# Storing the nodes' first relu rows from the first sums stage of a graph kernel, with a map of slots in place of carried columns

**Trace summary.** One profiled execution on the slowest core, in us unless ns is written; L12 is line 12 of the kernel. 1 busy time (PEld: TensorE's weight loads), 2 busy tenths in 40 slices (PEclk: granted clock), 3 DMA queues, 4 the chain that ended last, 5 costly groups with the idle time before them and its releaser, 6 DMA issues. The chain is left out here.

```text
span 4867.8 us, 64505 instructions
## 1 busy us (share of the span) xinstructions
PE 4141.6 (85%) x17636; PEld 2513.8 (52%) x17636; DVE 3786.7 (78%) x6230; ACT 2449.2 (50%) x7096; POOL 2133.0 (44%) x1949
## 2 busy tenths in 40 slices
PE   7699999967777769992488878887999997999997
PEld 4477777755555545551255545554444443444443
DVE  4488888866666659996799979998777775777775
ACT  3355555547777766662366666664333332333332
POOL 2477777745444437761000002323333331566664
PEclk9899999989888889996799989998999998999998
DMA  8777777756666646662576644554323232434342
GB/s 275 249 222 225 224 225 224 225 157 188 176 175 175 175 131 203 205 205 67 146 202 193 196 137 159 173 172 147 86 77 85 77 84 61 114 109 120 109 120 59
DMA packets 591040, 772.94 MB, mean 159 GB/s; under 512 B 72945, under 2 KB 305026, under 8 KB 590686
## 3 DMA queue, kind: packets, MB, share of 16 engines
q1 hardware_dynamic: 528014, 640.01, 43.1%
q0 software_dynamic: 59040, 125.44, 9.2%
q10 hardware_dynamic: 3632, 3.37, 0.2%
HBM read 498.59 MB, written 275.47 MB: 159 GB/s over the span
## 5 line engine op out<-in xcount | busy, mean ns | idle before, releaser
L141 POOL DMA_INDIRECT round_at_src<-x,map_src x392 | 435.7, 1111 | 476.1 <-PE round_ps_t L119 364.9
L133 POOL DMA_INDIRECT second_at_src<-h,of_src_s x196 | 228.2, 1164 | 373.0 <-PE second_ps_s L119 299.7
L141 POOL DMA_INDIRECT scores_at_src<-x,map_src x196 | 273.8, 1397 | 154.0 <-PE scores_ps_s L119 63.6
L154 POOL MEMSET nodes_minus_half<- 128x4 f32 x1 | 0.1, 102 | 667.0 <-POOLq L38 667.0
L1514 POOL TENSOR_TENSOR nodes_rstd<-nodes_shifted,nodes_minus_half 128x4 f32<-128x4 f32 x98 | 135.7, 1384 | 331.0 <-DVE nodes_shifted L1586 331.0
L1776 ACT ACTIVATE round_hid<-round_ps_hid,cols_s 128x512 f32<-128x512 f32 x196 | 124.1, 684 | 309.6 <-PE round_ps_hid L1729 309.6
L1845 DVE TENSOR_TENSOR_SCAN round_total<-round_keep,round_total,round_hid 128x512 f32<-128x512 f32 x192 | 236.1, 1270 | 49.2 <-ACT round_hid L1776 49.2
L133 POOL DMA_INDIRECT first_at_dst<-in_x,of_dst_s x196 | 223.0, 1138 | 59.9 <-issue 59.9
L148 POOL DMA_INDIRECT h<-first_rows,of_goal_s x196 | 200.7, 1024 | 81.4 <-issue 58.8
L133 POOL DMA_INDIRECT first_at_src<-in_x,of_src_s x196 | 192.5, 982 | 71.0 <-issue 59.4
L148 POOL DMA_INDIRECT out<-round_res,of_goal_s x196 | 197.6, 1008 | 56.9 <-issue 56.6
(11 more groups left out here) (386 smaller groups left out, 12957.1 us busy)
## 6 DMA issues: line engine op xcount, KB each, us to landing
x<-first_x SPq DMA_DIRECT2D x196, 256.0 KB
h<-hidden_h POOLq DMA_DIRECT2D x98, 260.0 KB, 4.6
hidden_xT<-in_xT SPq DMA_DIRECT2D x98, 256.0 KB, 4.6
first_xT<-in_xT SPq DMA_DIRECT2D x98, 256.0 KB, 2.9
second_x<-x SPq DMA_DIRECT2D x98, 256.0 KB, 3.4
x<-second_x SPq DMA_DIRECT2D x98, 256.0 KB
scores_x_in<-x SPq DMA_DIRECT2D x98, 256.0 KB
x<-scores_x SPq DMA_DIRECT2D x98, 256.0 KB, 2.5
```

The costliest lines, as they stand in the source:

```text
L133: pool.indirect_dma_start(out=rows[:, u, :], out_offset=None, in_=table, in_offset=bass.IndirectOffsetOnAxis(ap=index[:, QUAD * n + u:QUAD ...
L141: pool.indirect_dma_start(out=rows[:, u, :], out_offset=None, in_=table, in_offset=bass.IndirectOffsetOnAxis(ap=column(QUAD * n + u), axis ...
```

**Starting point.**

- time, median of 3 runs: 4871.87 us (4869.02 to 4874.77)
- profiled execution: 4869.6 us, span 4867.8 us
- PE busy: 4141.6 us (85%)
- DVE busy: 3786.7 us (78%)
- ACT busy: 2449.2 us (50%)
- POOL busy: 2133.0 us (44%)
- HBM read, written: 498.59 MB, 275.47 MB

**Task.**

```python
def _sage_conv(x, src, dst, Wl, bl, Wr, n_nodes):
    agg = jax.ops.segment_sum(x[src], dst, num_segments=n_nodes)
    cnt = jax.ops.segment_sum(jnp.ones((src.shape[0],), x.dtype), dst, num_segments=n_nodes)
    mean = agg / jnp.maximum(cnt, 1.0)[:, None]
    return mean @ Wl.T + bl + x @ Wr.T
h = jax.nn.relu(_sage_conv(x, src, dst, W1l, b1l, W1r, N_NODES))
L0 = _sage_conv(h, src, dst, W2l, b2l, W2r, N_NODES)

x = _layernorm(x + L0)
x = _layernorm(x + L1_gnn(x, edge_index, ...))   # attention over the edges
x = _layernorm(x + L2_gnn(x, edge_attr_128, ...)) # three-layer MLP, own layer norm
x = _layernorm(x + L3_gnn(x, edge_attr_26, ...))  # two rounds of messages and GRU
```

**Modification.** The stage `hidden_nodes` is gone. `sage_first` turns its own relu columns (`hT`) back to rows in the bank `ps_t`, which the turn of `x1` also uses, VectorE copies them to `hid`, and SyncE stores them to `h1`. The rows of the edge groups go as blocks to places behind the nodes' rows. What GpSimd scatters (four indirect transfers for an edge group, as before) is now 8 bytes for a slot into a small table `map`; `sage_second` gathers that table by source and then gathers `h1` by the result, eight indirect transfers for an edge group instead of four. In `sage_first` and in the last node stage the sum of squares comes with ScalarE's square (`sum_squares`, four instructions) and VectorE's reduction is gone. In `sage_second` the turn of `rows` and the product behind it come one half later and behind the second matrix product, and an addition moves from GpSimd to VectorE. In `attend` the scaling of `rows` moves from VectorE to ScalarE; in the first edge round the scan of `count` moves to the end of VectorE's half.

```diff
@@ build
         prepare(nc, g, d)
-        hidden_nodes(nc, g, d)
         sage_first(nc, g, d)
@@ sage_first, SyncE
+                if ok(n := h - 2):
+                    sp.wait_ge(hid_done, n + 1)
+                    sp.dma_start(group_rows(g.h1, n), hid[n % 2][:, :, :]).then_inc(hid_stored[n % 2], 16)
+                if (k := edge_at(h, 5)) is not None:
+                    sp.wait_ge(rows_done, k + 1)
+                    sp.dma_start(slot_rows(g.h1, k, g.kept), rows[k % 2][:, :, :]).then_inc(rows_stored[k % 2], 16)
@@ sage_first, GpSimd
                 if (m := k - 4) >= 0:
-                    pool.wait_ge(rows_done, m + 1)
-                    spread(pool, g.h1, rows[m % 2], g.of_goal, m, g.nodes, scattered[m % 2])
+                    pool.wait_ge(firsts_done, 1)
+                    for u in range(QUAD):
+                        c = QUAD * m + u
+                        pool.indirect_dma_start(out=g.map, out_offset=bass.IndirectOffsetOnAxis(ap=g.of_goal[:, c:c + 1], axis=0),
+                                                in_=g.slot_cols[:, c, :], in_offset=None, bounds_check=g.nodes - 1, oob_is_err=False
+                                                ).then_inc(mapped, 16)
@@ sage_first, TensorE
                 if ok(n := h - 3):
                     pe.wait_ge(x1_done, n + 1)
                     need(pe, x1T_done, n)
+                    need(pe, hid_done, min(h - 1, of))
                     turn_tiles(pe, ps_t, x1[n % 2], g.ident).then_inc(turned, 1)
...
                     pair(ps_v, hT[n % 2], g.w["W2rC"], xT[n % 4], g.centre).then_inc(v_summed, 1)
+                    need(pe, hid_done, n)
+                    need(pe, x1T_done, n - 2 + 1 if n >= 2 else 0)
+                    turn_columns(pe, ps_t, hT[n % 2], g.ident).then_inc(hid_turned, 1)
@@ sage_first, ScalarE
                 if ok(n := h - 1):
                     act.wait_ge(v_done, n + 1)
-                    act.activation(dev.tiles(h, 0), v[n % 2][:, :, :], ACT.Square, scale=ROOT).then_inc(dev.squared[0], 1)
+                    dev.sum_squares(act, h, 0, v[n % 2][:, :, :])
@@ sage_first, VectorE
-                if 1 < h:
...
-                    dve.tensor_reduce(dev.var[h % 2][:, :], dev.square[(h - 1) % 2][:, :, :], mybir.AxisListType.X, ALU.add
-                                      ).then_inc(dev.var_done, 1)
...
                     dve.tensor_tensor(pre[k % 2][:, :, :], in_tiles(ps_h), per_tile(g.row[:, 0, :]), ALU.add).then_inc(pre_done, 1)
+                if ok(n := h - 1):
+                    dve.wait_ge(hid_turned, n + 1)
+                    reusable(dve, hid_stored, n)
+                    dve.tensor_copy(flat3(hid[n % 2]), ps_t[:, :]).then_inc(hid_done, 1)
@@ sage_second, GpSimd
-            for k in range(edges + 4):
+            for k in range(edges + 2):
                 if k < edges:
-                    need(pool, src_turned, k - 2)
                     need(pool, mapped, k - 2)
-                    fetch(pool, at_src[k % 3], g.h1, g.of_src, k, src_rows[k % 3])
-                for n in (2 * k - 4, 2 * k - 3):
-                    if ok(n):
-                        add_beta(n)
+                    fetch(pool, place[k % 3], g.map, g.of_src, k, place_here[k % 3])
+                if (m := k - 2) >= 0:
+                    need(pool, src_turned, m - 2)
+                    pool.wait_ge(mapped, m + 1)
+                    fetch_kept(pool, at_src[m % 3], g.h1, lambda c: g.map_src[:, c, 0:1], m, src_rows[m % 3])
@@ sage_second, TensorE
-                if (k := edge_at(h, 4)) is not None:
-                    pe.wait_ge(rows_done, k + 1)
-                    need(pe, logit_done, k)
-                    turn_tiles(pe, ps_x, rows[k % 2], g.ident).then_inc(rows_turned, 1)
-                if (k := edge_at(h, 5)) is not None:
-                    pe.wait_ge(rowsT_done, k + 1)
-                    pe.matmul(ps_x[:, :], g.att_dst[:, :], rowsT[k % 2][:, :], start=True, stop=True).then_inc(l_summed, 1)
...
                     pe.matmul(ps_2[:, :], g.w["W2"][:, :], hid1[n % 2][:, :], start=True, stop=True).then_inc(summed2, 1)
+                if (k := edge_at(h, 5)) is not None:
+                    pe.wait_ge(rows_done, k + 1)
+                    need(pe, logit_done, k)
+                    turn_tiles(pe, ps_x, rows[k % 2], g.ident).then_inc(rows_turned, 1)
+                if (k := edge_at(h, 6)) is not None:
+                    pe.wait_ge(rowsT_done, k + 1)
+                    pe.matmul(ps_x[:, :], g.att_dst[:, :], rowsT[k % 2][:, :], start=True, stop=True).then_inc(l_summed, 1)
@@ sage_second, VectorE
+                if ok(n := h - 3):
+                    landed(dve, x2_here, n)
+                    need(dve, v3_done, n - 5)
+                    dve.tensor_tensor(extra[n % 6][:, :, :], x2[n % 5][:, :, :], per_tile(g.row[:, 4, :]), ALU.add).then_inc(extra_done, 1)
@@ attend
+                if (k := at(h, 9)) is not None:
+                    act.wait_ge(ending_done, k + 1)
+                    reusable(act, stored, k)
+                    for j in range(QUAD):
+                        last = act.activation(rows[k % 2][:, j, :], v3[k % 2][:, j, :], ACT.Copy, scale=ending[k % 2][:, j:j + 1])
+                    last.then_inc(rows_done, 1)
...
-                    dve.tensor_tensor(rows[k % 2][:, :, :], v3[k % 2][:, :, :], per_node(ending[k % 2][:, :]), ALU.mult).then_inc(rows_done, 1)
@@ last_nodes
-                    act.activation(square[n % 3][:, :, :], value[n % 3][:, :, :], ACT.Square, scale=ROOT).then_inc(squared, 1)
+                    for j in range(QUAD):
+                        last = act.activation(square[n % 3][:, j, :], value[n % 3][:, j, :], ACT.Square, scale=ROOT, accum_out=var[:, n % 3, j:j + 1])
+                    last.then_inc(squared, 1)
...
-                    dve.tensor_reduce(var[:, n % 3, :], square[n % 3][:, :, :], mybir.AxisListType.X, ALU.add).then_inc(var_done, 1)
```

More of the change, by code:

```diff
@@ L228, in _ @@
             sp.dma_start(g.share_row.rearrange("o (p c) -> p (o c)", p=P), run_share[:, :]).then_inc(run_stored, 16)
-            sp.wait_ge(run_stored, 64)
+            sp.dma_start(g.map.rearrange("(p n) c -> p (n c)", p=P), d["node_ids"].rearrange("(p n) c -> p (n c)", p=P)).then_inc(run_stored, 16)
+            sp.wait_ge(run_stored, 80)
         @block.scalar
@@ L385, in _ @@
             last.then_inc(third_products, 1)
[L389 to L456, removed]
@@ L502, in sage_first @@
         meanT, dstT, eT = ([ph.sb(f"{n}{b}", [P, GROUP]) for b in range(2)] for n in ("meanT", "dstT", "eT"))
-        rows, pre = ([ph.sb(f"{n}{b}", [P, QUAD, wide]) for b in range(2)] for n, wide in (("rows", P + 2), ("pre", P)))
+        rows, pre, hid = ([ph.sb(f"{n}{b}", [P, QUAD, P]) for b in range(2)] for n in ("rows", "pre", "hid"))
+        half = g.tiles // 2
+        count = [ph.sb(f"count{k}", [half, P]) for k in range(2)]
         ps_a, ps_v, ps_t, ps_u, ps_g = (ph.ps(n) for n in ("ps_a", "ps_v", "ps_t", "ps_u", "ps_g"))
@@ L511, in sage_first @@
         keep_here, share_here, edge_here = (ph.sems(n, 3) for n in ("keep_here", "share_here", "edge_here"))
-        scattered, pre_stored, edge_stored = (ph.sems(n) for n in ("scattered", "pre_stored", "edge_stored"))
+        count_here, count_turned, firsts_done, mapped = (ph.sem(n) for n in ("count_here", "count_turned", "firsts_done", "mapped"))
+        hid_turned, hid_done, hid_stored, rows_stored = ph.sem("hid_turned"), ph.sem("hid_done"), ph.sems("hid_stored"), ph.sems("rows_stored")
+        pre_stored, edge_stored = (ph.sems(n) for n in ("pre_stored", "edge_stored"))
         (src_turned, dst_turned, totalled, mean_done, dstT_done, edge_totalled, e_summed, eT_done, e_turned, rows_done, p_summed,
@@ L529, in _ @@
         def _(sp):
+            counts = g.count_row.rearrange("o (t p) -> (o t) p", p=P)
+            for k in range(2):
+                sp.dma_start(count[k][:, :], counts[k * half:(k + 1) * half, :]).then_inc(count_here, 16)
             for h in range(-3, halves):
@@ L553, in _ @@
                     sp.dma_start(group_rows(g.x2, n), x2[n % 2][:, :, :]).then_inc(x2_stored[n % 2], 16)
-            for sems, count in ((x1_stored, of), (x2_stored, of), (pre_stored, edges), (edge_stored, edges)):
-                all_landed(sp, sems, count)
+            for sems, times in ((x1_stored, of), (x2_stored, of), (hid_stored, of), (pre_stored, edges), (edge_stored, edges), (rows_stored, edges)):
+                all_landed(sp, sems, times)
         @block.gpsimd
@@ L606, in _ @@
                     turn_tiles(pe, ps_d, at_dst[k % 3], g.ident).then_inc(dst_turned, 1)
+                if h == 1:
+                    pe.wait_ge(count_here, 32)
+                    for k in range(2):
+                        last = pe.transpose(ps_h[:, k * half:(k + 1) * half], count[k][:, :], g.ident[0:half, 0:half])
+                    last.then_inc(count_turned, 1)
                 if (k := edge_at(h, 2)) is not None:
+                    pe.wait_ge(firsts_done, 1)
```

(96 more changed lines are left out.)

27 lines of the change are left out of this document (8 added, 19 removed).

**Outcome.** The changed kernel takes 5311.56 us (median of 4 runs, 5309.14 to 5315.91) against 4873.32 us for the kernel before beside it (4 runs). The ratio is 1.09, with a 95% interval of 1.0881 to 1.0919: slower by 9%. The profiled execution has a span of 5307.9 us, 440.1 us more than before.

A forecast was written before the change was run, and what follows sets the result against it. The prediction took the stages to have different limits and summed them one by one: -150 + 205 - 105 - 40 - 20 = -110 us, shaded to 4775 us, range 4690 to 4870.

The forecast's parts named there:

- Second stage: Second sums stage: turning rows a half later ends TensorE's 152.6 us wait for VectorE's rows; two thirds come back, -105 us.
- The hidden stage: Hidden stage before the first sums stage: it goes, with its groups, fill and barrier, about -150 us.
- The first sums stage: First sums stage: a serial loop through VectorE's copy of hidden rows, 20.2 us for two halves, and lower clock, +205 us.
- The node stage: Last node stage: bound by VectorE, it loses 66.4 us of reductions, of which -40 us count before TensorE binds.
- Attend: Attend stage: the scaling moved from VectorE to ScalarE gives -20 us.
- The edge rounds: Edge rounds: bound by TensorE, they stay as they are.
- The way named for a slower end: Second stage keeps its period behind another wait, first pays its loop in full, clock falls: about 4900 us, slower 0.10.

**Why the prediction was wrong.**

The forecast was 4775 us, from 4690 to 4870, and the kernel took 5311.56. One term turned the sign, and it is that of the second stage: a gain of 105 us forecast, a loss of 417 measured. With the gain that was forecast there, the rest as measured would have ended at about 4790 us, inside the range.

**The main cause.** The change moves an addition in the second sums stage from GpSimd to VectorE. That addition frees the buffer that SyncE's next load waits for. GpSimd had made it early; VectorE makes it in the middle of its half. SyncE issues in its program's order, so the store of VectorE's result stood behind that waiting load. In the trace after one such store left 18.5 us after its result was made; in the kernel before one left 0.4 us after. VectorE waited for such stores to land, 445 us in all. The stage went from 766 to 1183 us. The kernel before with this one move alone took 5271.83 us, 397 us more; the changed kernel with the addition back on GpSimd took 4861.62 us, and with two more buffers for the load 4936.45 us. With the turn of `rows` put back instead it took 5309.36 us, practically the changed kernel's time. The cost of the operation itself, 0.69 us in each of 98 halves, is 68 us busy and by far not the loss. The two cures, the addition on GpSimd and the added buffers, differ by 75 us, though VectorE waits for the store at most 1.6 us in all under either; that difference was not taken apart.

**Second stage: 105 us less forecast, 417 more measured.** The step said that TensorE's idle time before the turn of `rows`, 152.6 us, would go, and that VectorE had 11.5 us of work in 15.2, so two thirds would come back. It counted the moved addition as work and never asked who waited for its semaphore. The removed wait itself was over-valued too: with the addition on GpSimd, where nothing else is in the way, the stage took 727 us, 39 less than before. Those 39 us hold the later turn and all else that changed there, gathers included; they weren't taken apart. With the addition back on GpSimd the whole kernel took 4861.62 us against 4867.11 before. So without the loss the rest of the change gains next to nothing, less than the 98 us that the forecast gave it.

**The hidden stage: 150 us forecast, 162 measured.** Right: the first sums stage starts at 41 us and no longer at 203.

**The first sums stage: 205 us more forecast, 198 measured.** TensorE's turn of `x1` now waits for VectorE's copy of the hidden rows, and that copy stands behind a sum from TensorE's same half. This serial loop was worked out from the trace before as 20.2 us for two halves, one of 10.8 and one of 9.5. The trace after has 20.07 us from 602.54 to 622.61 us, in halves of 9.34 and 10.73, with waits of TensorE for the copy of 2.64 and 1.62 us (timeline of TensorE).

```profile
602.54 0.63 PE L119 MATMUL first_ps_t<-ident,first_x 128*128 128x128 f32 x4 [2.64 <-DVE first_hid L685]
...
611.88 0.63 PE L119 MATMUL first_ps_t<-ident,first_x 128*128 128x128 f32 x4 [1.62 <-DVE first_hid L685]
...
622.61 0.63 PE L119 MATMUL first_ps_t<-ident,first_x 128*128 128x128 f32 x4 [2.64 <-DVE first_hid L685]
```

Loop and size were right, and that wasn't luck. But it isn't the only limit that rose. With the copy made earlier in VectorE's half the kernel took 5221.2 us, 90 less. With turn and copy left out altogether the stage still took 898 us against 834 before, so 64 us are held by something else as soon as the loop is gone: candidates are ScalarE's squares, busy 589.38 us of the stage after against 408.71 before, and the added stores. That was not separated.

**The node stage: 40 us less forecast, 2 measured.** The step was that a stage with VectorE busy 95% of the time is bound by it. VectorE's busy time fell from 443.73 to 385.45 us, and the period stayed at 4.6 us. Both traces show the same loop: TensorE's turn waits 0.49 us for ScalarE's copy `vT`, which follows `update`, which waits for TensorE's product. Before and after:

```profile
3100.44 0.63 PE L119 MATMUL nodes_ps_v<-ident,nodes_v_in 128*128 128x128 f32 x4 [0.49 <-ACT nodes_vT L1560]
...
3105.03 0.63 PE L119 MATMUL nodes_ps_v<-ident,nodes_v_in 128*128 128x128 f32 x4 [0.49 <-ACT nodes_vT L1560]
```

```profile
3602.62 0.63 PE L119 MATMUL nodes_ps_v<-ident,nodes_v_in 128*128 128x128 f32 x4 [0.49 <-ACT nodes_vT L1533]
...
3604.84 1.02 PE L1510 MATMUL nodes_ps_z<-nodes_vT,w_whh 128*128 128x512 f32 x2
...
3605.90 0.69 ACT L1528 ACTIVATE nodes_update<-nodes_ps_z,gate_bias 128x512 f32<-128x512 f32 x1 [1.06 <-PE nodes_ps_z L1510]
...
3606.48 0.58 ACT L1533 COPY nodes_vT<-nodes_ps_v 128x512 f32<-128x512 f32 x1
...
3607.20 0.63 PE L119 MATMUL nodes_ps_v<-ident,nodes_v_in 128*128 128x128 f32 x4 [0.49 <-ACT nodes_vT L1533]
```

That the loop sets the period is read from the two traces; no run tested it.

**Attend and the edge rounds.** Attend was to give 20 us by VectorE's moved scaling and cost 23 more (583 against 560), with ScalarE busy 425.85 us in place of 368.80. The scaling went to an engine for which TensorE was waiting there already: its waits for ScalarE's `hid` last 1.80 us each in a stretch of the trace before (68.5 us, 38 times) and 2.18 us after (78.6 us, 36 times). The edge rounds were to stay and gave 33 us, in the first round, whose scan of `count` moved: TensorE's wait there for VectorE's `newT` fell from 33.3 us to 4.5. Both are read from the traces; no run tested them.

**The way named for a slower end.** The forecast had the kernel end at about 4900 us if the second stage met another wait, such as the chain of the two gathers. It did meet another wait, but a much costlier one, and the chain wasn't it: with eight gathers in place, the stage ran in 727 us once the addition was back on GpSimd.

**What to carry to other kernels.**

When an operation moves to another engine, list the semaphores that it raises and ask when their waiters now get through, and what stands behind those waiters in their programs; a load that waits in an issuing queue also holds the stores behind it. When several waits of about equal size appear at once, undo their possible sources one at a time. Here the source was the one that ended with a transfer, found by following who let that transfer leave; the others were only late in company. An engine that is busy 95% of a stage need not bind it: look for an idle gap that comes back in every period on another engine.

**What the runs showed of the hardware that was not expected.**

A square of 128x128 taken with ScalarE's accumulator is two records, 297 ns for the square and 186 ns for the read of the accumulator (means of 784 of each in the first stage, for v and v2 together). The two overlap, so they don't add up: four such pairs take 1.18 us (607.47 to 608.65 us), one every 0.29 us, where one square of 128x512 without it had taken 0.63 us. Over the first stage ScalarE is busy 180.67 us more (589.38 against 408.71).

The granted clock of the second stage was 0.89 before, 0.78 in the changed kernel, 0.72 with the turn of `rows` put back, and 0.95 with the addition on GpSimd; TensorE's busy time for the same 2450 products was 595.92, 643.33, 678.15 and 550.22 us. So with more waits the same products took TensorE longer here. That is no measure of the loss: at 0.72 in place of 0.78 TensorE was busy 35 us more, and the stage took 1179 us against 1183, since another wait set its time.
